# Causal row maxima of an attention kernel: 18 steps a quad instead of 20, diagonal blocks gathered, and four rotations on other engines

**Profiler page.** One profiled execution on the slowest core, in us unless ns is written; L12 is line 12 of the kernel. 1 busy time (PEld: TensorE's weight loads), 2 busy tenths in 40 slices (PEclk: granted clock), 3 DMA queues, 4 the chain that ended last, 5 costly groups with the idle time before them and its releaser, 6 DMA issues.

```text
span 315.5 us, 6183 instructions; the slowest of 8 cores (309.8 to 315.5 us)
## 1 busy us (share of the span) xinstructions
PE 300.8 (95%) x2338; PEld 173.7 (55%) x2338; DVE 235.6 (75%) x315; ACT 180.8 (57%) x216; POOL 117.3 (37%) x183
## 2 busy tenths in 40 slices
...
GB/s 150 281 29 127 173 160 225 166 184 28 43 219 117 0 2 109 238 29 84 181 144 24 162 161 8 64 61 168 22 137 155 15 25 53 4 67 75 35 0 133
DMA packets 22656, 32.00 MB, mean 101 GB/s; under 512 B 6948, under 2 KB 12708, under 8 KB 22628
## 3 DMA queue, kind: packets, MB, share of 16 engines
...
q10 hardware_dynamic: 512, 0.79, 1.1%
...
...
## 4 chain that ended last, share of the span: by engine, by line
PE 76%; DMA 7%; DVE 5%; ACT 5%; SPq 3%; issue 2%; POOL 1%; POOLq 0%; DVEq 0%; ACTq 0%
PE psum L759 18%; PE psum L707 11%; PE psum L737 10%; PE psum L602 9%; PE psum L622 5%; PE psum L650 5%; PE psum L714 4%; DVE pmax L1005 4%; ACT pt L871 4%; PE psum L664 4%; DMA su<-oev 3%; DMA sc<-rsum_dram 2%; PE psum L651 2%; PE psum L590 2%; SPq L464 1%
## 5 line engine op out<-in xcount | busy, mean ns | idle before, releaser
L1005 DVE TENSOR_REDUCE pmax<-psum 128x2 f32<-128x1024 f32 (+3 forms) x160 | 172.0, 1113 | 33.1 <-PE psum L714 20.9
L871 ACT ACTIVATE pt<-psum 128x1024 f32<-128x1024 f32 x144 | 142.3, 1029 | 63.1 <-PE psum L737 62.1
L759 PE MATMUL psum<-pt,v_aug 128*17 128x512 f32 (+3 forms) x768 | 78.3, 496 | 1.5 <-ACT pt L871 1.2
L707 PE MATMUL psum<-ks,qs 48*128 48x512 f32 (+3 forms) x384 | 69.1, 384 | 2.2 <-DVE pmax L1005 1.1
L737 PE MATMUL psum<-qs,ks 50*128 50x512 f32 (+3 forms) x384 | 67.2, 389 | 2.6 <-ACT pt L871 0.7
L1153 POOL TENSOR_SCALAR_AFFINE_SELECT pt<-pt 128x256 f32<-128x256 f32 (+1 forms) x48 | 23.0, 482 | 98.7 <-ACT pt L871 98.4
L737 PEld LDWEIGHTS psum<-qs,ks 50*128 50x128 f32 x384 | 33.2, 186 | 40.9 <-ACT pt L871 13.9
L707 PEld LDWEIGHTS psum<-ks,qs 48*128 48x128 f32 x384 | 34.4, 184 | 32.7 <-ACT pt L871 11.1
L714 PE MATMUL psum<-maskr,identr 64*128 64x128 f32 (+1 forms) x384 | 35.4, 261 | 0.0
L714 PEld LDWEIGHTS psum<-maskr,identr 64*128 64x128 f32 x384 | 33.9, 187 | 2.3
L602 PE MATMUL psum<-xnT,wqk 128*128 128x512 f32 x64 | 29.8, 600 | 0.0
...
## 6 DMA issues: line engine op xcount, KB each, us to landing
...
```

Source lines behind the costliest of these rows:

```text
L707: last = nc.tensor.matmul(bank[:, a, n * w:(n + 1) * w], fr(qset[rows, p, i * P:(i + 1) * P]), fr(kset[rows, p, key0:key0 + w]), start=(n ...
L759: last = nc.tensor.matmul(values_of(q, half)[32 * h:32 * h + VC, f:HALF], v_aug[b][:, jj, g * QH + h, :], src[:, a, at:at + HALF - f], sta ...
L871: nc.scalar.activation(pt_of(q, r)[:], bank_of("E", q, r), ACT.Exp, scale=SCORE_SCALE).then_inc(signal["act", "E"], 1)
L1005: nc.vector.tensor_reduce(pmax[:, :, pairs[0]:pairs[-1] + 1, i, c], src, AX, ALU.max).then_inc(signal["dve", "MAX"], 1)
```

**Old kernel.**

- time, median of 3 runs: 317.93 us (317.86 to 318.97)
- the profiled execution: 318.38 us; span of its slowest core 315.5 us (the 8 cores: 309.8 to 315.5)
- PE busy: 300.8 us, 95% of the span, 2338 matmuls
- VectorE (DVE) busy: 235.6 us, 75%
- ScalarE (ACT) busy: 180.8 us, 57%
- GpSimd (POOL) busy: 117.3 us, 37%
- reduction of MAX steps, L1005: 160 operations, 172.0 us
- exponentials, L871: 144 operations, 142.3 us
- mask products, L714: 384 matmuls, 35.4 us
- chain that ended last: PE 76%; DMA 7%; DVE 5%; ACT 5%

**Task.**

```python
def _L0_attn_ref(x, w_qkv, b_qkv, w_out, b_out):
    q, k, v = split(x @ w_qkv.T + b_qkv)        # 16 heads of 16
    q, k = _rope(q, k)                          # rotation of even/odd pairs by cos, sin
    scores = einsum('bhtd,bhsd->bhts', q, k) / sqrt(16)
    probs = softmax(where(causal, scores, -inf))
    return einsum('bhts,bhsd->bhtd', probs, v) @ w_out.T + b_out

xn = _layernorm(x)
x = x + _L0_attn_ref(xn, ...) + _L0_ffn_ref(xn, ...)   # ffn: base product, 8 gated rank-8 products
```

**Modification.** The MAX steps of a quad are packed anew. The 128 x 128 blocks on the diagonal, which were the last 128 columns of eight different widths of step, are taken out and gathered: a "D" step holds the diagonal blocks of two neighbouring query blocks for both head pairs (four blocks of 128 columns in each bank, eight score products), and there are four D steps a quad. Keys left of the diagonal go to "N" steps (two key blocks, both pairs, one in each half), "M" steps (one and three key blocks of one pair, with two reductions) and, as before, "F" steps of 512 columns. The mask products remain in D steps only, four a step: each now covers 64 columns of all four blocks, thus 256 columns in one matmul, with the mask as weights and the identity as what moves. A quad has 16 mask products (before: 48) and 72 score products of MAX (before: 48: 8, 8, 8 and 24 of 128, 256, 384 and 512 columns; after: 40, 8, 8 and 16). The columns of the score products are as many as before; those of the masks go from 8192 to 4096 a quad.

The copies of mask and identity to the other half of the partitions by four DMAs are gone; GpSimd writes three mask tiles instead. The four units of the second batch are all rotated by ScalarE and GpSimd (before: units 0 and 1 by VectorE). All lists of steps and of banks are new.

```diff
 MAXES = []
-for _i in range(BLK):
-    for _c, _key0, _w in [(0, 0, min(_i + 1, HBLK) * P)] + ([(1, HALF, (_i - HBLK + 1) * P)] if _i >= HBLK else []):
-        MAXES += [(_i, _c, _key0, _w, p) for p in ([(0, 1)] if _w <= HALF // 2 else [(0,), (1,)])]
+for _h in range(2):
+    _i0, _key0 = HBLK * _h, HALF * _h
+    MAXES += [("D", [(i, i * P, P, p, (2 * p + i - d) * P) for p in range(PAIRS) for i in (d, d + 1)]) for d in (_i0, _i0 + 2)]
+    if _h:
+        MAXES += [("F", [(i, 0, HALF, p, 0)]) for i in range(HBLK, BLK) for p in range(PAIRS)]
+    MAXES += [("N", [(_i0 + 2, _key0, 2 * P, p, 2 * P * p) for p in range(PAIRS)])]
+    MAXES += [("M", [(_i0 + 1, _key0, P, p, 0), (_i0 + 3, _key0, 3 * P, p, P)]) for p in range(PAIRS)]
...
@@ ORDER, the VectorE list: QK.1.0 to QK.1.3 leave it; they are now in the GpSimd list, QA.1.0 to QA.1.3 in the ScalarE list
...
-        identr = sb("identr", [P, 2, P])
-        maskr = sb("maskr", [P, 2, P])
+        identr = sb("identr", [P, P])
+        later = sb("later", [P, 3, P])
...
-        pmax = sb("pmax", [P, 2, PAIRS, BLK, 2])
+        pmax = sb("pmax", [P, 2, PAIRS, BLK, 3])
...
-            def other_halves():
-                sp.wait_ge(mask_ready, 1)
-                for tile_ in (identr, maskr):
-                    for a in range(2):
-                        sp.dma_start(tile_[ROWS64 * a:ROWS64 * (a + 1), 1, :], tile_[ROWS64 * (1 - a):ROWS64 * (2 - a), 0, :]).then_inc(mask_landed, 16)
...
             def max_scores(q, m):
...
-                for n, p in enumerate(pairs):
+                for n, (i, key0, w, p, at) in enumerate(parts):
                     for a in range(2):
                         rows = slice(ROWS64 * a, ROWS64 * a + STACK)
-                        last = nc.tensor.matmul(bank[:, a, n * w:(n + 1) * w], fr(qset[rows, p, i * P:(i + 1) * P]), fr(kset[rows, p, key0:key0 + w]),
-                                                start=(n == 0), stop=not diagonal, skip_group_check=True)
-                if diagonal:
+                        last = nc.tensor.matmul(bank[:, a, at:at + w], fr(qset[rows, p, i * P:(i + 1) * P]), fr(kset[rows, p, key0:key0 + w]),
+                                                start=(n == 0), stop=(kind != "D"), skip_group_check=True)
+                if kind == "D":
                     for n in range(2):
                         for a in range(2):
                             rows = slice(ROWS64 * a, ROWS64 * (a + 1))
-                            dst = bank[:, a, 0:len(pairs) * w].rearrange("p (n w) -> p n w", w=w)[:, :, w - P:w]
-                            last = nc.tensor.matmul(dst, fr(identr[rows, n, :]), fr(maskr[rows, n, :]).unsqueeze(1).broadcast_to([ROWS64, len(pairs), P]),
-                                                    start=False, stop=(n == 1), skip_group_check=True)
+                            dst = bank[:, a, :].rearrange("p (n w) -> p n w", w=P)[:, :, n * ROWS64:(n + 1) * ROWS64]
+                            last = nc.tensor.matmul(dst, fr(later[rows, (n - a) % 3, :]), fr(identr[rows, a * ROWS64:(a + 1) * ROWS64]).unsqueeze(1).broadcast_to([ROWS64, len(parts), ROWS64]),
+                                                    start=False, stop=True, skip_group_check=True)
...
             def reduce_scores(q, m):
...
-                src = bank_of("MAX", q, m)[:, :, 0:len(pairs) * w].rearrange("p a (n w) -> p a n w", w=w)
-                nc.vector.tensor_reduce(pmax[:, :, pairs[0]:pairs[-1] + 1, i, c], src, AX, ALU.max).then_inc(signal["dve", "MAX"], 1)
+                bank = bank_of("MAX", q, m)
+                i, _, w, p, _ = parts[0]
+                if kind == "D":
+                    src = bank.rearrange("p a (k i w) -> p a k i w", k=PAIRS, w=w)
+                    last = nc.vector.tensor_reduce(pmax[:, :, :, i:i + 2, DIAG_SLOT], src, AX, ALU.max)
+                elif kind == "N":
+                    last = nc.vector.tensor_reduce(pmax[:, :, :, i, SAME_SLOT], bank.rearrange("p a (k w) -> p a k w", w=w), AX, ALU.max)
+                elif kind == "F":
+                    last = nc.vector.tensor_reduce(pmax[:, :, p, i, FULL_SLOT], bank, AX, ALU.max)
+                else:
+                    for i, _, w, p, at in parts:
+                        last = nc.vector.tensor_reduce(pmax[:, :, p, i, SAME_SLOT], bank[:, :, at:at + w], AX, ALU.max)
+                last.then_inc(signal["dve", "MAX"], 1)
```

More of the change, by code:

```diff
@@ L55 @@
 MAXES = []
-for _i in range(BLK):
-    for _c, _key0, _w in [(0, 0, min(_i + 1, HBLK) * P)] + ([(1, HALF, (_i - HBLK + 1) * P)] if _i >= HBLK else []):
-        MAXES += [(_i, _c, _key0, _w, p) for p in ([(0, 1)] if _w <= HALF // 2 else [(0,), (1,)])]
+for _h in range(2):
[5 more added lines that the diff above has]
+    MAXES += [("M", [(_i0 + 1, _key0, P, p, 0), (_i0 + 3, _key0, 3 * P, p, P)]) for p in range(PAIRS)]
+    if _h == 0:
+        NMAX0 = len(MAXES)
 NMAX = len(MAXES)
-NMAX0 = sum(1 for m in MAXES if m[0] < HBLK)
+DIAG_SLOT, SAME_SLOT, FULL_SLOT = 0, 1, 2
 PIECES = [(0, (0,)), (0, (1,))] + [(q, (0, 1)) for q in range(1, LASTQ)] + [(LASTQ, (1,)), (LASTQ, (0,))]
@@ L99 @@
     "pe": steps("""
[L100 to L119, removed]
@@ L120 @@
-    PV.6.8 E.7.7 PV.6.9 E.7.8 MAX.7.4 E.7.9 PV.7.3 E.7.10 MAX.7.5 E.7.11 PV.7.4 E.7.12 MT.0.9 E.7.13-14 PV.7.5 E.7.15-16 PV.7.6 E.7.17 PV.7.7 E.7.0-1
-    PV.7.8 E.7.2 PV.7.9 E.7.3-4 SS.1.1 PV.7.0 SV.1.1 PV.7.1-2 LO.1.0 SS.1.0 O.1.3 SV.1.0 O.1.2 LP.1.0
+    T.0.0 CS.0.1 CS.0.0 V.0.0 T.0.1 CS.0.2-3 V.0.1 QK.0.1 T.0.2 QK.0.0 T.0.3 V.0.2 QK.0.2-3 V.0.3 QK.0.7 VB.0.0 QK.0.6 QK.0.4 GT.0.0 QK.0.5 F.0.1-2
+    F.0.0 F.0.3 MAX.0.0 T.1.0-1 MAX.0.1-3 T.1.2 QK.1.0 T.1.3 QK.1.1 MAX.0.4-8 MT.0.0 QK.1.5 QK.1.3 MAX.0.9-10 V.1.1 MAX.0.11 E.0.0 MAX.0.12 QK.1.2
@@ new lines @@
+    MAX.0.13 E.0.1 MAX.0.14 V.1.3 MAX.0.15 E.0.2 MAX.0.16 V.1.0 MAX.0.17 MAX.1.0 E.0.3 MAX.1.1 MT.0.1 QK.1.4 MAX.1.2 E.0.4 MAX.1.3-5 V.1.2 MAX.1.6
+    E.0.5 MAX.1.7 PV.0.0 MAX.1.8 E.0.6 PV.0.1 MAX.1.9 E.0.7 PV.0.2 QK.1.6-7 MAX.1.10 E.0.8 PV.0.3 E.0.9 MAX.1.11 GT.1.0 MAX.1.12 E.0.10 PV.0.4 MAX.1.13
+    E.0.11 MAX.1.14 F.1.2 E.0.12 MAX.1.15 E.0.13 F.1.0 MAX.1.16 E.0.14 MAX.1.17 PV.0.5 E.0.15 MAX.2.0-1 F.1.1 MT.0.2 F.1.3 MAX.2.2 E.0.16 MAX.2.3
+    PV.0.6 MAX.2.4-5 E.0.17 PV.0.7 E.1.0 MAX.2.6-7 E.1.1 PV.0.8 E.1.2 MAX.2.8 PV.0.9 E.1.3 MAX.2.9-10 E.1.4 PV.1.0 MAX.2.11 E.1.5 MAX.2.12 PV.1.1 E.1.6
@@ new lines @@
+    MAX.2.13 PV.1.2 E.1.7 MAX.2.14 E.1.8 MAX.2.15 E.1.9 MAX.2.16-17 E.1.10 MAX.3.0 E.1.11 PV.1.3 E.1.12 MAX.3.1 PV.1.4 MAX.3.2 E.1.13 PV.1.5 MT.0.3
+    MAX.3.3 E.1.14 MAX.3.4 PV.1.6 E.1.15 MAX.3.5 E.1.16 MAX.3.6 E.1.17 MAX.3.7 E.2.0 MAX.3.8 PV.1.7 MAX.3.9-10 E.2.1 PV.1.8 E.2.2 MAX.3.11 PV.1.9 E.2.3
+    MAX.3.12 E.2.4-5 MAX.3.13-14 PV.2.0 MAX.3.15 E.2.6 PV.2.1 E.2.7 MAX.3.16 PV.2.2 MAX.3.17 E.2.8-9 MAX.4.0 E.2.10 MAX.4.1 PV.2.3 E.2.11 MT.0.4
+    MAX.4.2 E.2.12 PV.2.4 MAX.4.3 E.2.13 MAX.4.4 PV.2.5 E.2.14 MAX.4.5-6 E.2.15 PV.2.6 MAX.4.7 E.2.16 MAX.4.8 PV.2.7 E.2.17 E.3.0 MAX.4.9 E.3.1 PV.2.8
@@ new lines @@
+    E.3.2 MAX.4.10 E.3.3 PV.2.9 MAX.4.11 E.3.4 PV.3.0 E.3.5 MAX.4.12 E.3.6 PV.3.1 MAX.4.13 E.3.7 MAX.4.14 E.3.8 PV.3.2 E.3.9 MAX.4.15 E.3.10 PV.3.3
+    MAX.4.16 E.3.11 PV.3.4 E.3.12 MAX.4.17 E.3.13 PV.3.5 E.3.14 MAX.5.0 E.3.15 MT.0.5 PV.3.6 MAX.5.1 E.3.16 MAX.5.2 PV.3.7 MAX.5.3 E.3.17 PV.3.8
+    MAX.5.4 E.4.0 PV.3.9 MAX.5.5 E.4.1 MAX.5.6 E.4.2-3 MAX.5.7 E.4.4 MAX.5.8 E.4.5 PV.4.0 MAX.5.9 E.4.6 MAX.5.10 PV.4.1 E.4.7 MAX.5.11 PV.4.2 E.4.8
+    MAX.5.12-13 E.4.9 MAX.5.14 E.4.10 PV.4.3 MAX.5.15 E.4.11 PV.4.4 MAX.5.16 E.4.12 MAX.5.17 O.0.3 O.0.1-2 MT.0.6 E.4.13 MAX.6.0 E.4.14 MAX.6.1 E.4.15
@@ new lines @@
+    MAX.6.2 PV.4.5 MAX.6.3 E.4.16 PV.4.6 MAX.6.4 E.4.17 MAX.6.5 PV.4.7 E.5.0 MAX.6.6 E.5.1 PV.4.8 MAX.6.7 E.5.2 PV.4.9 MAX.6.8-9 E.5.3 O.0.0 E.5.4
+    MAX.6.10-11 E.5.5-7 MAX.6.12 PV.5.0 MAX.6.13 E.5.8 MAX.6.14 PV.5.1 E.5.9 MAX.6.15 PV.5.2 E.5.10 MAX.6.16-17 E.5.11 MAX.7.5 E.5.12 PV.5.3 MAX.7.6
+    E.5.13 PV.5.4 MT.0.7 E.5.14 MAX.7.7 PV.5.5 E.5.15 MAX.7.8 E.5.16 PV.5.6 MAX.7.9 E.5.17 PV.5.7 E.6.0 MAX.7.10 E.6.1 PV.5.8 E.6.2 MAX.7.11 E.6.3
+    PV.5.9 MAX.7.12 E.6.4 PV.6.0 MAX.7.13 E.6.5 MAX.7.14 PV.6.1 E.6.6 MAX.7.15 PV.6.2 E.6.7 MAX.7.16 E.6.8 PV.6.3 E.6.9 MAX.7.17 E.6.10 PV.6.4 E.6.11
@@ L122 @@
+    MAX.7.0 E.6.12 MT.0.8 E.6.13 PV.6.5 E.6.14 MAX.7.1 E.6.15 PV.6.6 E.6.16 MAX.7.2 E.6.17 PV.6.7 E.7.5 MAX.7.3 E.7.6 PV.6.8-9 E.7.7-8 MAX.7.4 E.7.9
+    PV.7.3 E.7.10 PV.7.4 E.7.11 MT.0.9 E.7.12-14 PV.7.5 E.7.15 PV.7.6 E.7.16-17 PV.7.7 E.7.0-1 PV.7.8 E.7.2 PV.7.9 E.7.3-4 SS.1.1 PV.7.0-2 SV.1.1
+    SS.1.0 LO.1.0 SV.1.0 O.1.3 LP.1.0 O.1.2
     """),
     "act": steps("""
-    AH.0.0 CS.0.1 T.0.1 CS.0.0 CS.0.3 T.0.0 T.0.3 V.0.0-1 T.0.2 N.1.1 V.0.3 hi.0.0 V.0.2 GE.0.0 CS.0.2 GT.0.0 K0.0.0 hi.0.1-2 N.1.0 T.1.1 T.1.0 N.1.3
@@ L125 @@
[L125 to L128, removed]
+    AH.0.0 T.0.0 CS.0.0 T.0.1 CS.0.1 CS.0.3 T.0.2 V.0.0-1 CS.0.2 T.0.3 hi.0.0 V.0.2-3 GE.0.0 K0.0.0 GT.0.0 hi.0.1 N.1.0-1 hi.0.2 K0.0.1 T.1.0-1 N.1.2-3
@@ new lines @@
```

(13 more changed lines are left out.)

47 lines of the change are left out of this document (24 added, 23 removed).

**Forecast.** TensorE was taken to bound the kernel; of its 10 to 18 us less work, 11 us was assumed and 7 us counted as won, so 317.9 - 7 = 311 us, with a range from 305.5 to 317.

**After the run.** Run time went up by 2.0%.

The changed kernel takes 325.1 us (median of 4 runs, 324.67 to 358.39) beside 318.3 us for the kernel before; the ratio is 1.0197, 95% interval 1.0138 to 1.0255. It is slower by about 2%, where 311 us had been forecast. (One of its four runs, at 358.39 us, had all eight cores at a lower clock, 0.81 to 0.91; the ratio leaves it out.)

The account below looks back on a forecast made before the run.

Parts of the forecast that it names:

- TensorE bounds the kernel where the change acts: Middle quads: TensorE sets the time, busy 38.63 of 40 us, with VectorE next at 35.31.
- TensorE does 10 to 18 us less; I take 11.: MAX steps: 21.6 us of masks go; 14.1 us of score products become 17.3 to 25.6 us.
- At the full granted clock.: Middle quads: TensorE's busy 38.63 of 40 us was read at full clock; no loss to a lower clock was priced.
- The start and the tail stay as they are.: Start, and tail after the last maxima: unchanged, so no time won or lost there.
- GpSimd and ScalarE take the rotations in a stretch where neither is near its limit.: Second batch's rotations: moving them from VectorE to these engines hardly shows in the time.
- The strongest way to the other side: Quad 0: GpSimd's slower rotations delay stacks or clearing, TensorE waits 10 us, ending at 320 us; slower overall had chance 0.08.
- VectorE ends some 3 us lighter.: VectorE: 16 more reductions add 2 or 3 us, eight rotation operations of 6 us in all go.

**Why the prediction was wrong.**

The main cause, outright: the new packing and the new lists win about 4 us on a core whose clock stays up, and two things that the forecast put at nothing give back more. TensorE's clock falls to 1.2 GHz in the middle quads of the changed kernel, which costs between 3.0 and 6.8 us in quad 3 alone and between 5 and 6 us in all, and the new order of the tail costs 5 us.

The sum, from the first MAX product to the end of the span: a core of the kernel before takes 266.6 us (median). With the old tail order put back in the changed kernel, a core whose clock does not fall in the middle takes 312.5 - 49.8 = 262.7 us, 4 us less. The tail adds 5.1 us (34.5 against 29.4). The changed kernel's median is 273.2 us, so 5.4 us are left for the falls of the clock. That figure is a remainder, but it can be held against an estimate. Quad 3 takes 24.4 us on cores without a fall and 30.4 us with 13.7 us at 1.2 GHz, with the same lists, which is 0.44 us lost per us. The eight cores of the changed kernel have 6.8 to 27.3 us (median 13.7) at 1.2 GHz between the first MAX product and the last transposed maxima, which makes 3 to 12 us (median 6.0). What each takes there above the core without a fall is 1.7 to 10.8 us (median 5.7), and the cores with the most time at 1.2 GHz have the most of it.

- "TensorE bounds the kernel where the change acts", read from 38.63 busy us in 40. This held in small part only. The kernel before with all mask products left out, 35.4 us of TensorE's busy time, took 319.15 us against 320.0. In quads 2 to 4, at full clock in both, some 9.5 us of masks went and the stretch got 2.8 us shorter; part of the rest came back as waits. Over the whole kernel the lower clock took most of what remained: with the clock held the masks would be worth some 7.5 us (an estimate by the 0.44 above). In the changed kernel quads 2 to 5 took 105.8 and 106.3 us on cores without a fall, against 103.3 before, 2.6 us of it for a feed-forward step that moved in: no gain where the forecast looked for it. The gain stands in quads 0 and 1, where the rotations moved too; the shares of packing, rotations and lists in it were not separated. Relieving VectorE alone in the changed kernel, by 33 us in all, brought nothing either (327.7 us). Which of the engines binds at a step was not settled. "Trainium Kernel Development and Optimization" of the Trainium skill, section "Performance Expectations", calls matmul busy time a bad metric for the distance to the roofline, since matmuls are pipelined; by that rule 95% busy says little about what TensorE's load is worth. The runs agree: without 384 matmuls TensorE's busy time was still 298.6 us, against 300.8, some of it at the lower clock.
- "TensorE does 10 to 18 us less; I take 11." This term was too large. Measured from the start of each matmul to the start of the next, over quads 2 to 5 at full clock, the masks went from 12.3 to 5.5 us and the score products of MAX from 25.8 to 30.3 us. That is 2.3 us less in four quads, 4.6 us in eight. The removed masks had been priced by the group's busy time, 21.6 us; by starts they are 6.8 us in four quads, 13.6 us in eight.
- "At the full granted clock." This is one of the two steps that turned the sign. The clock was taken as given, and in these runs it followed what TensorE had to do. In the kernel before, stretches of 5 us without a PV step held 2.4 GHz, with mask products among the score products; with the masks left out the same stretch at 200 us was followed by 1.2 GHz on all 8 cores. The changed kernel has fewer mask products and a longer stretch without a PV step (6.0 us at 126 us), and on all 8 cores the clock falls in or behind it, on core 0 after 3.7 us of it, in which no mask product stands. With each mask product issued twice the fall near 147 us went from 7 cores of 8 to none. How much of the fall near 130 us is due to the masks and how much to the longer stretch is open; moving a PV step into it was not tried. Four of the five falls between 204 and 221 us are of another kind: TensorE had waited 1.8 to 3.0 us ahead of them. "TensorE: Matmul & The Clock Gate" of the Trainium skill, section "A second HAM failure mode: psum-queue depth-cycling", tells of a bf16 kernel cycling through PSUM whose micro-idles between groups of matmuls make the clock swing between its two levels. This agrees in kind for the falls near 130 and 147 us, where the longest wait of TensorE ahead of them is 0.24 and 0.65 us.
- "The start and the tail stay as they are." This is the other. The start did (46.9 and 45.5 us to the first MAX product). The tail went from 29.8 to 34.5 us, because the new lists put GpSimd's last scaling ahead of the clearing that TensorE waits for, and the scaling products of the other half behind the PV steps. Restoring all of that order took it to 29.4 us, and the fall of the clock near 297 us, which comes behind a wait of 2.2 us or more, went with it; restoring GpSimd's two steps alone took it to 33.7. The new lists were part of the change, and the forecast gave them no term.
- "GpSimd and ScalarE take the rotations in a stretch where neither is near its limit." The forecast had them hardly show. Quad 0 went from 30.7 to 27.6 us, and giving the rotations back to VectorE made it 37.8 us (part of that from where they were put, and from falls of the clock there), so they seem to have helped there; their share was not measured alone. The strongest way to the other side, a wait of 10 us for the slower rotations, did not come about. The kernel lost time in another way than the one that was priced.
- "VectorE ends some 3 us lighter." This held. It went from 235.6 to 231.4 us busy, 4.2 us.
